# Start of the small-head attention: order of row clearing, two queues for the first stacks, and the first maxima sent ahead of batch 3's stack

**Profiler page.** One profiled execution on the slowest core, in us unless ns is written; L12 is line 12 of the kernel. 1 busy time (PEld: TensorE's weight loads), 2 busy tenths in 40 slices (PEclk: granted clock), 3 DMA queues, 4 the chain that ended last, 5 costly groups with the idle time before them and its releaser, 6 DMA issues. The chain is left out here.

```text
span 2538.8 us, 57656 instructions
## 1 busy us (share of the span) xinstructions
PE 2145.2 (84%) x17560; PEld 1604.7 (63%) x17560; DVE 1854.7 (73%) x6303; ACT 1283.2 (51%) x3797; POOL 1349.4 (53%) x1890
## 2 busy tenths in 40 slices
PE   3879721799999999917999699999999999999998
PEld 3479720355555555507999567777777777777776
DVE  6557573577878887634666588888888888888886
ACT  1123231266655655604555466566666656566665
POOL 1746532143665556464666455555555555555555
PEclk9989855599989998958999899999999999999999
DMA  7258554355545444116787300000000000000000
GB/s 139 70 154 244 171 162 60 39 53 54 64 62 64 62 58 64 30 53 199 234 243 242 132 16 20 15 21 21 21 21 21 19 13 21 21 21 21 21 11 7
DMA packets 186064, 188.22 MB, mean 74 GB/s; under 512 B 19760, under 2 KB 158128, under 8 KB 185520
## 3 DMA queue, kind: packets, MB, share of 16 engines
q1 hardware_dynamic: 172592, 159.10, 28.8%
q0 software_dynamic: 13312, 27.49, 3.7%
HBM read 116.26 MB, written 46.43 MB: 64 GB/s over the span
## 5 line engine op out<-in xcount | busy, mean ns | idle before, releaser
L1895 POOL TENSOR_TENSOR a_prob<-a_prob,a_rec 128x256 f32<-128x256 f32 (+1 forms) x512 | 413.1, 828 | 475.6 <-DVE a_rec L2065 475.6
L1980 ACT ACTIVATE a_prob<-a_prob,a_nmax 128x128 f32<-128x128 f32 (+1 forms) x1024 | 452.6, 444 | 269.4 <-DVE a_nmax L2052 269.4
L1287 ACT ACTIVATE f_prob<-f_ps_t 128x512 f32<-128x512 f32 x512 | 300.9, 601 | 248.2 <-PE f_ps_t L1581 245.0
L1375 DVE TENSOR_REDUCE f_nmax<-f_ps_s 128x2 f32<-128x512 f32 x512 | 345.5, 686 | 101.0 <-PE f_ps_s L1572 95.1
L2052 DVE CUSTOM_DVE_ANT_0 a_prob<-a_ps_s,a_future 128x128 f32<-128x128 f32 (+1 forms) x1024 | 304.2, 353 | 11.6 <-PE a_ps_s L2160 0.7
L689 POOL DMA_INDIRECT scratch_outs<-y,places x224 | 231.9, 1035 | 77.3 <-issue 70.8
L1572 PE MATMUL f_ps_s<-f_ks,f_qs 65*128 65x256 bf16 x1024 | 215.3, 295 | 51.5 <-DVE f_nmax L1375 37.5
L2172 PE MATMUL a_ps_t<-ident,a_prob 128*128 128x128 f32 x1536 | 234.6, 282 | 9.7 <-ACT a_probT L1989 4.0
L2160 PE MATMUL a_ps_s<-a_kT,a_qT 64*128 64x128 f32 (+1 forms) x2048 | 237.4, 350 | 0.0
L577 PE MATMUL a_ps_q<-a_slab_hi,a_w_hi 128*128 128x256 f32 x512 | 166.7, 326 | 76.0 <-DVE a_z L2076 54.9
L719 ACT ACTIVATE w_hi<-w 128x512 fp32r<-128x512 f32 x112 | 70.6, 631 | 298.1 <-DMA w<-in_w 298.1
(11 more groups left out here) (284 smaller groups left out, 5047.9 us busy)
## 6 DMA issues: line engine op xcount, KB each, us to landing
w<-in_w SPq DMA_DIRECT2D x112, 578.0 KB, 4.2
xr<-scratch_rows SPq DMA_DIRECT2D x112, 130.0 KB, 3.5
f_qs<-f_parts SPq DMA_DIRECT2D x192, 64.0 KB
f_ks<-f_parts SPq DMA_DIRECT2D x192, 64.0 KB
scratch_xnT<-xnT_b SPq DMA_DIRECT2D x16, 256.0 KB, 2.1
scratch_x_rows<-x SPq DMA_DIRECT2D x4, 1024.0 KB, 5.5
f_slab<-scratch_xnT SPq DMA_DIRECT2D x32, 128.0 KB, 2.1
a_slab<-scratch_xnT SPq DMA_DIRECT2D x32, 128.0 KB, 2.1
```

What stands on the lines that cost most here:

```text
L1287: nc.scalar.activation(prob[g % 2][:, k, :], ps_t[h % 2][:], ACT.Exp).then_inc(exp_done, 1)
L1375: nc.vector.tensor_reduce(nmax[j % 2][:, :, h], ps_s[h % 2][:].rearrange("p (r k) -> p r k", r=2), AX_X, ALU.max, negate=True).then_inc(ma ...
L1895: last = nc.gpsimd.tensor_tensor(cols, cols, over(rec[p % 2][:, q, :], (q + 1) * P, 2), ALU.mult)
L1980: last = nc.scalar.activation(prob[p % 4][:, h, cols], prob[p % 4][:, h, cols], ACT.Exp, bias=nmax[p % 2][:, q, h:h + 1], scale=-1.0, accu ...
```

**Starting point.**

| | before |
|---|---|
| median of 3 runs | 2537.61 us (2537.17 to 2563.35) |
| profiled execution, its own time | 2540.58 us |
| its span | 2538.8 us |
| TensorE busy | 2145.2 us (84%) |
| VectorE busy | 1854.7 us (73%) |
| ScalarE busy | 1283.2 us (51%) |
| GpSimd busy | 1349.4 us (53%) |
| first and last scores by keys (L1581) start | 476.9 and 1074.8 us |

**Reference program.**

```python
def _attention(x, Wq, bq, Wk, bk, Wv, bv, Wo, bo):
    b, s, d = x.shape
    dh = d // H                                   # H = 16, dh = 8
    q = (x @ Wq + bq).reshape(b, s, H, dh)
    k = (x @ Wk + bk).reshape(b, s, H, dh)
    v = (x @ Wv + bv).reshape(b, s, H, dh)
    scores = jnp.einsum('bqhd,bkhd->bhqk', q, k) / math.sqrt(dh)
    attn = jax.nn.softmax(scores, axis=-1)
    out = jnp.einsum('bhqk,bkhd->bqhd', attn, v).reshape(b, s, d)
    return out @ Wo + bo
...
x = x + _layernorm(_attention(x, Wq, bq, Wk, bk, Wv, bv, Wo, bo), ln1_g, ln1_b)
```

**Modification.** VectorE clears the rows of `qs` of batches 0 and 1 first, then splits batches 0 and 1, and clears the rest afterwards; GpSimd clears three of the blocks for batches 2 and 3. SyncE waits only for the rows of the batch whose stack it sends. For batches 0 and 1 SyncE issues the six DMAs of the queries, and ScalarE's queue the six of the keys. SyncE sends the maxima of batch 0 and the slab of batch 4 between the stacks of batches 2 and 3. VectorE splits batch 2 ahead of batch 0's maxima and batch 3 ahead of batch 1's, where it split both ahead of all maxima. The value buffers' column of ones is counted by a semaphore of its own. The loop is as before.

```diff
@@ -1087,7 +1087,8 @@
         oT_done, rec_done, on_ready = sem("oT_done"), sem("rec_done"), sem("on_ready")
         back_done, onT_ready, z_done, z_ready = sem("back_done"), sem("onT_ready"), sem("z_done"), sem("z_ready")
         STACKED = 16 * 2 * len(PAIRS)
-        W_ALL, FILLS = 16 * 8, 3 * 4 + 2
+        W_ALL = 16 * 8
+        rows_cleared, v_ones = sem("rows_cleared"), sem("v_ones")
 
         def exists(m):
             return not isinstance(m, int) or 0 <= m < N
@@ -1108,13 +1109,13 @@
                     wait(sp, v_done, q - 3)
                     sp.dma_start(slab[j][:], d["xnT"][:, bass.ds(q * T, T)]).then_inc(slab_in[j], 16)
 
-                def stack(q, j):
+                def stack(q, j, halves=(0, 1)):
 
 
                     sp.wait_ge(parts_ready, q + 1)
                     for s_, pair in enumerate(PAIRS):
-                        for z, (dst, part) in enumerate(zip((qs[j], ks[j]), pair)):
-                            sp.dma_start(dst[8 * s_:8 * s_ + 8, :, :], parts[j % 2][:, part, z, :])\
+                        for z in halves:
+                            sp.dma_start((qs[j], ks[j])[z][8 * s_:8 * s_ + 8, :, :], parts[j % 2][:, pair[z], z, :])\
                               .then_inc(stack_in[j], 16)
 
                 def maxima(q, j):
@@ -1130,12 +1131,16 @@
                 sp.dma_start(gw[:], d["gate1"]).then_inc(e_in, 16)
                 for w, n in ((gb, "gate1_b"), (g1, "ln1_g"), (b1, "ln1_b")):
                     sp.dma_start(w[:], d[n].to_broadcast([P, w.shape[1]])).then_inc(e_in, 16)
-                sp.wait_ge(filled, FILLS)
-                sp.wait_ge(ones_filled, 4)
-                for q in range(4):
-                    stack(q, q)
+                sp.wait_ge(rows_cleared, 2)
+                stack(0, 0, (0,))
+                sp.wait_ge(rows_cleared, 4)
+                stack(1, 1, (0,))
+                sp.wait_ge(rows_cleared, 7)
+                sp.wait_ge(ones_filled, 7)
+                stack(2, 2)
                 maxima(0, 0)
                 load(4, 0)
+                stack(3, 3)
 
                 def step(m, j):
                     if exists(m + 1):
@@ -1156,7 +1161,9 @@
             def _(pool):
                 for m in ks:
                     nc.gpsimd.memset(in_pairs(m[64:STACK, :, :]), PAIR_OF_ONES).then_inc(ones_filled, 1)
-                pool.wait_ge(ones_filled, 4)
+                for m in (ks[2][32:64, :, :], ks[3][32:64, :, :], qs[2][32:64, :, :]):
+                    nc.gpsimd.memset(in_pairs(m), 0.0).then_inc(ones_filled, 1)
+                pool.wait_ge(ones_filled, 7)
                 route_constants(nc, pool, r, e_set)
                 nc.gpsimd.tensor_copy(r["filled"][:], r["region"][:]).then_inc(e_set, 1)
                 nc.gpsimd.memset(chosen[:], 0.0).then_inc(e_set, 1)
@@ -1319,8 +1326,20 @@
                 act.wait_ge(w_in, W_ALL)
                 nc.scalar.activation(bq[:], bq[:], ACT.Copy, scale=DH_B ** -0.5).then_inc(bq_scaled, 1)
                 act.wait_ge(bq_scaled, 1)
-                for q in range(4):
-                    project(q, q)
+                def stack_keys(q, j):
+                    act.wait_ge(parts_ready, q + 1)
+                    for s_, pair in enumerate(PAIRS):
+                        act.dma_start(ks[j][8 * s_:8 * s_ + 8, :, :], parts[j % 2][:, pair[1], 1, :])\
+                           .then_inc(stack_in[j], 16)
+
+                project(0, 0)
+                project(1, 1)
+                project(2, 2)
+                act.wait_ge(ones_filled, 2)
+                act.wait_ge(filled, 2)
+                stack_keys(0, 0)
+                project(3, 3)
+                stack_keys(1, 1)
                 turned(0, 0)
 
                 def step(m, j):
@@ -1498,19 +1517,23 @@
                         dve.wait_ge(routed, c + 1)
 
 
+                for m in (qs[0][32:64, :, :], qs[0][64:M_ROW, :, :], qs[1][32:64, :, :], qs[1][64:M_ROW, :, :]):
+                    nc.vector.memset(in_pairs(m), 0.0).then_inc(rows_cleared, 1)
+                first_part(0, 0)
                 nc.vector.memset(slot_f[:], 0.0).then_inc(counts_free, 1)
-                for m in v:
-                    nc.vector.memset(m[:], 0.0).then_inc(v_zeroed, 1)
+                nc.vector.memset(v[0][:], 0.0).then_inc(v_zeroed, 1)
+                first_part(1, 1)
+                nc.vector.memset(v[1][:], 0.0).then_inc(v_zeroed, 1)
                 dve.wait_ge(v_zeroed, 2)
                 for m in v:
-                    nc.vector.memset(m[:, :, :, 8:9], 1.0).then_inc(filled, 1)
-                for m in [m[32:64, :, :] for m in (*qs, *ks[2:4])] + [m[64:M_ROW, :, :] for m in qs]:
-                    nc.vector.memset(in_pairs(m), 0.0).then_inc(filled, 1)
+                    nc.vector.memset(m[:, :, :, 8:9], 1.0).then_inc(v_ones, 1)
+                for m in (qs[2][64:M_ROW, :, :], qs[3][32:64, :, :], qs[3][64:M_ROW, :, :]):
+                    nc.vector.memset(in_pairs(m), 0.0).then_inc(rows_cleared, 1)
                 dve.wait_ge(w_in, W_ALL)
-                for q in range(4):
-                    first_part(q, q)
+                dve.wait_ge(v_ones, 2)
                 values(0, 0)
                 for q in range(2):
+                    first_part(q + 2, q + 2)
                     for h in range(H):
                         maximum(q, q, h)
                     if q == 0:
@@ -1682,7 +1705,7 @@
                     project(q, q)
                 pe.wait_ge(qk_ready, 4)
                 values(0, 0)
-                pe.wait_ge(filled, FILLS)
+                pe.wait_ge(v_ones, 2)
                 pe.wait_ge(ones_filled, 4)
                 for q in range(2):
                     for h in range(H):
```

**Outcome.** Change in run time: -1.1%.

The changed kernel took 0.9887 of the time of the kernel before, 95% interval 0.9854 to 0.9919. On 2537.6 us that is 28.7 us less (20.6 to 37.0), or 2509 us, against 2512 forecast. This ratio leaves out the seven slowest of the 20 runs of the changed kernel and none of the 20 of the kernel before, so it is more likely too large a gain than too small: over all runs the medians are 2523.78 and 2542.98 us, 19.2 us apart.

A forecast was written before the change was run, and what follows sets the result against it. The opening was taken as bound by VectorE's memsets, then the stack DMAs, and the loop by TensorE. Savings of 22 us without faster transfers or 29 with them gave 26 us taken, so 2512 us, range 2503 to 2523.

The forecast's parts named there:

- 26 forecast: Opening of the small attention: scores by keys start 26 us earlier, taken between 22 and 29 us.
- The early start of the transfers: Opening: first split follows the projection at about 401 us, first stack DMA at 405.3, 10.7 us earlier.
- the second queue's worth: First two stacks: moved a quarter faster by the second queue, 29 us saved instead of 22.
- The share of busy DMA engines: Stack DMAs: the share stood at 0.66 with one queue, so the second queue may add to the gain.
- The last link: End of the opening: batch 2's stack, ahead of the maxima's DMA, lands at 453 or 446, scores by keys at 455 or 448.
- The forecast's bound of 25 us for both rows of maxima: Opening: two batches of maxima, about 25 us from batch 0's landing, forbid saving more than some 31 us.
- The danger it named: Loop's second step: shared engines and ScalarE held up make batch 3's stack late; the kernel ends at 2543 us.
- the start's gain reaches the end: Loop: TensorE stays the limit, so a start N us earlier ends the kernel N us earlier.

The follow-up runs named there:

- one queue: The changed kernel with all stack DMAs of batches 0 and 1 in SyncE's queue again; scores by keys from 64.7 us, whole time 2545.90 us.
- late rows: The changed kernel with VectorE clearing all ten blocks before the first split and SyncE waiting for all; scores by keys at 73.7 us, whole time 2518.72 us.
- maxima split first: The changed kernel with GpSimd splitting batch 0's maxima ahead of batch 3's parts; scores by keys at 59.9 us, whole time 2519.95 us.

**Why the kernel became faster, and which steps of the forecast missed.**

**The main cause is the opening of the small attention.** The loop's scores by keys start 63.6 us after the start of that stage, 64.0 in a second trace, where the kernel before took 89.4 and 88.2 us: 24.2 to 25.8 us less, against 26 forecast. The measured gain of the whole kernel is 28.7 us with an interval of 20.6 to 37.0, or 19.2 us between the medians of all runs; the shift of the start lies between the two.

**The early start of the transfers was foreseen to the size.** The forecast held that the first split no longer waits for memsets and the first stack DMA goes 10.7 us earlier. It went 11.1 us earlier (17.4 against 28.5 us after the start of the stage). With the rows cleared late again and the rest of the change kept, the scores by keys started at 73.7 us: the early rows are worth 10.1 us of the 25.8. With the early rows as the only part of the change, the start came at 72.4 us instead of 89.4 (88.2 in a second trace). Of these 17.0 us, 10.7 are the earlier first DMA, 4.8 are stacks that came in faster in that execution (30.5 against 35.3 us for the first two), and 1.5 are the DMA of the maxima, which no longer ended last. The other 8.8 of the 25.8 us are the second queue and the order of the maxima together.

**The step that failed is the second queue's worth.** The forecast took 22 us without faster transfers and 29 us if the second queue moved the first two stacks a quarter faster, so up to 7 us for the queue. With the keys put back into SyncE's queue the scores by keys started at 64.7 us instead of 63.6: 1.1 us. The first two stacks were in 31.3 us after the first DMA with one queue, and 26.4 with two (read in the kernel with two queues whose splits wait for both stacks); so they did come faster, but the first maxima need only batch 0, which took 17.3 us with one queue and 18.4 with two. The share of busy DMA engines, which the forecast read as room, did not grow. Stretches of these transfers, with the columns bounds, length, busy time of TensorE, its loads, VectorE, ScalarE and GpSimd, clock, DMA share, GB/s; first the changed kernel, then the kernel with the early rows alone and one queue:

```profile
409.00:421.00 12.00, 1.22 (x4) 0.93 (x4) 2.63 (x4) 0.84 (x2) 0.00 (x0) 0.50 0.66 58
...
421.00:427.00 6.00, 4.47 (x16) 1.20 (x16) 4.70 (x8) 0.00 (x0) 3.41 (x3) 0.50 0.58 98
```

```profile
409.00:421.00 12.00, 0.85 (x4) 0.55 (x4) 2.52 (x2) 0.00 (x0) 0.00 (x0) 0.50 0.66 55
...
421.00:427.00 6.00, 1.01 (x4) 0.43 (x4) 0.43 (x1) 0.00 (x0) 3.41 (x3) 0.50 0.66 62
```

While batch 0's stack is under way the share is 0.66 in both, and the rate 58 against 55 GB/s. Nor did batch 0 have this rate to itself. From 403 us until it was in, at 421.75 us, SyncE's queue moved 0.63 MB and ScalarE's 0.47 MB, where each half of a stack is 0.39 MB: SyncE's queue had gone on to batch 1's queries while keys of batch 0, the last to land, were still under way in the other. Only from about 421 us do two queues reach 98 GB/s where one has 62, at no higher share; all five traces with two queues have such a stretch in their first two stacks and none with one. So the queue speeds up batch 1, which the first maxima do not need, and not batch 0; why the rate rises there no run shows. The Trainium skill ("DMA: Bandwidth & Descriptors", section "Issuing engines are not separate DMA queues") says that DMAs of different issuing engines run on the same 16 DMA engines and interleave, so that a second issuer saves only the time of issuing. The first pair of rows agrees (58 against 55 GB/s), the second does not (98 against 62), and there the measurement decides.

**The last link was another one.** The forecast put the DMA of batch 0's maxima, behind batch 2's stack, at the end of the opening, at 60.5 to 67.5 us by its own sum (448 to 455 on the clock of its trace). In the changed kernel the first scores by keys do not wait for that DMA. The end is set by the maxima of batches 0 and 1 on VectorE, 11 us each, with a gap of 5.5 us between them, because GpSimd splits batch 3's parts ahead of batch 0's maxima. With these two exchanged on GpSimd the gap fell to 1.7 us and the start came at 59.9 us, 3.7 us earlier. The forecast's bound of 25 us for both rows of maxima had no such gap in it: from batch 0's stack to the scores by keys the changed kernel needs 27.8 us. So two misses, a queue worth less and a gap not seen, lie under a total that came out right, and luck had a part in that: for the start without a faster queue the forecast's sum gives 67.5 us, where 64.7 were measured, with stacks that came in 4 us faster than in its trace; for the start with it 60.5, where 63.6 were measured; and the forecast took a value between the two. The danger it named, batch 3's stack coming late for the loop, did not show: in the 70 us from the first scores by keys TensorE waits for no stack in the changed kernel's trace.

**The order of the maxima** is worth 4.3 us with two queues: with the maxima behind both splits and behind batch 3's stack the scores by keys started at 67.9 us. The order lets VectorE work on batch 0 while batch 1's stack comes in, and the second queue shortens the wait for that stack. Each covers for the other: without both the start is 8.8 us later, without the queue alone 1.1, without the order alone 4.3.

**That the start's gain reaches the end** is borne out by the 20 timed runs of each kernel, whose gain of 19 to 29 us is of the size of the shift, and not by a single trace. The loop from the first to the last scores by keys, the same code in ten traces, took between 587.8 and 634.9 us, with the clock as the visible difference: its mean over the loop was 0.93 in the shortest and 0.85 in the longest. Part of it sits at the loop's start: the clock came up there 5.5 to 6.8 us after the first scores by keys in five of the traces, and 31 to 32 us after in the other five. The early rise is worth 7 to 10 us: from the first scores by keys to the first normalised rows that GpSimd takes up it is 35.2 to 38.3 us with it and 45.2 to 45.5 us without. Both traces of the changed kernel have the early rise and both of the kernel before the late one, but three of the kernels with only one part of the change undone or moved (one queue, late rows, maxima split first) have the late one too, one of them with an even earlier start. Whether the change makes the early rise more likely is open; the measured gain leaves room for a share of it and does not need it.

**Also open** is why the first transfers were slower in the traces of the kernel before. Batches 0 and 1 took 35.3 and 33.6 us there, and 31.9 us with matmuls filled into TensorE's waits, against 31.3 and 30.5 us in the two kernels with early rows and one queue. Up to about 4 us of the 25.8 may be this difference: with the waits filled the scores by keys of the kernel before began at 85.7 us, 22.1 us later than in the changed kernel.

**What to carry to other kernels.**

Where one-time work (clearing, constants) stands ahead of the first transfer of a pipeline, put it in the order in which its results are needed: here taking it away cost 10 us. Before counting on a second DMA queue, ask which wait it would end; while the consumer was busy with the first batch, a faster second one was worth 1.1 us. And after moving one engine's order, read the in-order queues of the others: a split of 3.5 us (three operations) ahead of a shorter one on GpSimd kept TensorE and VectorE waiting over 5 us, and exchanging the two won back 3.7 us.

**What the runs showed of the hardware that was not expected.**

TensorE was busy without a gap from the first scores by keys and still stayed at 1.2 GHz (granted clock 0.50) for about 31 us in the kernel before, and in its second trace too:

```profile
472.20:482.20 10.00, 9.95 (x48) 6.05 (x52) 5.25 (x10) 5.19 (x10) 1.64 (x4) 0.50 0.00 0
482.20:492.20 10.00, 10.00 (x58) 4.33 (x58) 5.04 (x8) 4.88 (x10) 2.47 (x3) 0.50 0.02 5
492.20:502.20 10.00, 10.00 (x58) 4.67 (x51) 4.46 (x9) 3.01 (x6) 0.69 (x3) 0.50 0.30 43
502.20:512.20 10.00, 9.97 (x86) 5.72 (x84) 6.10 (x12) 6.18 (x13) 3.43 (x3) 0.92 0.62 53
```

These are stretches of the second trace from its first scores by keys, with the columns bounds, length, busy TensorE, its loads, VectorE, ScalarE, GpSimd, clock, DMA share, GB/s. The matmuls per 10 us go from 58 to 86 when the clock rises (mean 0.92 in that stretch). In the second trace of the changed kernel the same loop had its rise after 5.5 us. Where the clock fell back to 0.50 in two other traces, TensorE had been idle just before: in the kernel before with filled waits the clock fell within TensorE's gap of 5.05 us, and in the kernel with the maxima behind both stacks it fell at 491.8 us, just behind a gap of 2.81 us. The Trainium skill ("TensorE: Matmul & The Clock Gate", section "Part 1: The HAM clock gate (the "warmup" mystery)") says that the gate's window runs freely, so that the moment of the rise differs between runs of one kernel. Between traces of one kernel the moment differs little here, 6.8 and 5.5 us in the changed kernel and 31.5 and 31.6 us in the kernel before; the large difference lies between kernels, and no run shows its cause. A delay of 31 us at full load is measured here, and a kernel's forecast has to allow for it.
